# Attention maximum pass: the maximum of two key pieces from a difference, its positive part and a fused add and maximum

**Profile.** The page is one execution under the profiler, slowest core; times in us unless marked ns, Lnnn a source line. Parts: engine busy times, 40 slices in busy tenths (PEclk is TensorE's granted clock), DMA queues, the critical chain, the costliest instruction groups (busy, mean ns, idle before and its releaser), DMA issues. The chain is left out here.

```text
span 2004.7 us, 30831 instructions
## 1 busy us (share of the span) xinstructions
PE 1739.2 (87%) x10621; PEld 802.4 (40%) x10621; DVE 1290.1 (64%) x3465; ACT 1019.5 (51%) x1702; POOL 183.4 (9%) x282
## 2 busy tenths in 40 slices
PE   5489999999897687799999997975899999995897
PEld 3222323232433433577777523331222222233565
DVE  2488989896494357566665333445898989946233
ACT  4247767677445553233334333342576767753442
POOL 0200000000000010000000151010000000010563
PEclk9679989899998799899999877995899999997898
DMA  3311111101100114000000000012111110025112
GB/s 118 90 48 36 41 41 46 36 28 35 46 0 0 37 58 124 23 1 1 1 1 1 1 0 0 0 40 68 45 55 45 43 50 23 23 69 167 37 42 90
DMA packets 60768, 80.77 MB, mean 40 GB/s; under 512 B 13472, under 2 KB 41688, under 8 KB 60312
## 3 DMA queue, kind: packets, MB, share of 16 engines
q1 hardware_dynamic: 57256, 72.12, 11.7%
q0 software_dynamic: 2496, 5.14, 0.9%
q10 hardware_dynamic: 864, 1.57, 0.3%
HBM read 45.56 MB, written 35.56 MB: 40 GB/s over the span
## 5 line engine op out<-in xcount | busy, mean ns | idle before, releaser
L375 ACT ACTIVATE att_probs<-att_s 128x1024 f32<-128x1024 f32 (+3 forms) x640 | 538.5, 900 | 305.1 <-PE att_s L413 194.8
L335 DVE TENSOR_REDUCE att_pmax<-att_p 128x1 f32<-128x512 f32 x768 | 484.6, 683 | 64.3 <-PE att_p L400 59.8
L400 PE MATMUL att_p<-kb,qb 64*128 64x512 bf16 (+3 forms) x1280 | 358.7, 380 | 47.0 <-DVE att_pmax L335 25.4
L432 PE MATMUL att_acc<-att_probs,vb 128*9 128x512 f32 (+3 forms) x2560 | 320.5, 555 | 0.0
L413 PE MATMUL att_s<-qb,kb 64*128 64x512 bf16 (+3 forms) x1280 | 274.3, 373 | 33.7 <-DMA qb<-att_turned 28.9
L400 PEld LDWEIGHTS att_p<-kb,qb 64*128 64x128 bf16 x1280 | 97.2, 95 | 410.6 <-DVE att_pmax L335 228.5
L334 DVE CUSTOM_DVE_ANT_0 att_masked<-att_p,consts 128x128 bf16<-128x128 f32 (+3 forms) x512 | 232.4, 485 | 38.2 <-PE att_p L400 36.9
L1220 ACT ACTIVATE moa_probs<-moa_s_ps,moa_negmax 128x512 f32<-128x512 f32 x128 | 87.9, 697 | 201.2 <-DVE moa_negmax L1190 201.2
L1161 PE MATMUL moa_acc<-moa_turned,values 128*128 128x128 f32 x1024 | 142.2, 282 | 4.7 <-DVE moa_turned L1180 3.0
L1139 PE MATMUL moa_s_ps<-keys,queries 128*128 128x512 f32 (+3 forms) x352 | 126.3, 483 | 16.1 <-PEq L1032 14.3
L1161 PEld LDWEIGHTS moa_acc<-moa_turned,values 128*128 128x128 f32 x1024 | 124.0, 191 | 31.2 <-DVE moa_turned L1180 25.4
(11 more groups left out here) (312 smaller groups left out, 2333.1 us busy)
## 6 DMA issues: line engine op xcount, KB each, us to landing
o_parts<-att_o_sb SPq DMA_DIRECT2D x62, 256.0 KB, 2.5
band<-near_band SPq DMA_DIRECT2D x8, 512.0 KB, 4.3
exp_w_sb<-in_L_ffn_w SPq DMA_DIRECT2D x4, 1024.0 KB, 10.1
att_strips<-o_parts SPq DMA_DIRECT2D x12, 256.0 KB, 3.4
near<-band SPq DMA_DIRECT2D x16, 192.0 KB, 3.8
kb<-k_rows SPq DMA_DIRECT2D x28, 96.0 KB
qb<-q_rows SPq DMA_DIRECT2D x28, 96.0 KB
choice_rows<-in_empty_rows SPq DMA_DIRECT2D x1, 2515.5 KB, 10.2
```

Source lines behind the costliest of these rows:

```text
L335: else: dve.tensor_reduce(place, p1[:, bank, 0:w], AX.X, ALU.max).then_inc(s_free, 1)
L375: act.activation(probs[:, x%N_PROBS, :, 0:w], s2[:, x%2, :, 0:w], ACT.Exp).then_inc(s_exp, 1)
L400: mm = pe.matmul(p1[:, bank, 0:w], qb[head(h), u, i*P:(i+1)*P], kb[head(h), u, k0:k0+w], start=True, stop=True)
L432: mm = pe.matmul(acc[strip:strip+HD+1, f:QB], vb[:, 2*n+h, t, :], probs[:, e%N_PROBS, h, 0:w], start=(t == 0 or (t == 1 and b > 0)), stop= ...
```

**Old kernel.**

| | before |
|---|---|
| median of 3 runs | 2009.16 us |
| profiled execution's own time, its span | 2006.54 us, 2004.7 us |
| busy, of the span: TensorE (PE) | 1739.2 us, 87% |
| VectorE (DVE) | 1290.1 us, 64% |
| ScalarE (ACT) | 1019.5 us, 51% |
| GpSimd (POOL) | 183.4 us, 9% |
| 200 to 250 us, in the first attention: PE, DVE, ACT | 48.41, 46.81, 38.09 us of 50 |
| 1500 to 1550 us, in the second: PE, DVE, ACT | 45.05, 43.80, 33.53 us of 50 |

**Computes.**

```python
q, k, v = (qkv[0], qkv[1], qkv[2])            # 16 heads x 2048 x 8
scores = jnp.einsum('bhqd,bhkd->bhqk', q, k) / np.sqrt(HD).astype(np.float32)
causal = jnp.triu(jnp.ones((s, s), dtype=bool), 1)
scores = jnp.where(causal[None, None], -jnp.inf, scores)
attn_w = jax.nn.softmax(scores, axis=-1)
attn = jnp.einsum('bhqk,bhkd->bhqd', attn_w, v)
```

**Modification.** In chunk 3 of the pairs 1 to 7 the first two full pieces of each row tile and head, A (keys 0 to 511) and B (keys 512 to 1023), are folded. TensorE writes A - B into one bank, as two matmuls that accumulate, the second with negated queries; ScalarE writes the positive part of it to `risen`; TensorE writes B into another bank; VectorE adds the two and takes the maximum of the sum in one instruction, as max(A, B) = B + max(A - B, 0). GpSimd negates the queries 1024 to 2047 of a pair. The bank of a difference is freed by ScalarE. The model that orders the work has the new steps, so the order changes too.

```diff
+FOLDED_CHUNKS = ((3,), (3,))
+FOLDED = {(n, c) for n in range(1, N_PAIR) for c in FOLDED_CHUNKS[n%2]}
+N_RELU = 4
+def role(x):
+    n, c, i, k0, w, h = PIECES[x]
+    if (n, c) not in FOLDED or k0 >= 2*QB: return "alone"
+    return ("difference", "base")[k0//QB]
...
-            pe = start+0.24*w+15+60*(k0+w == P*(i+1))
-            vector = max(vector, pe+HOP)+115+1.042*w
-            freed.append(vector)
+            what, diagonal = role(piece), k0+w == P*(i+1)
+            pe = start+0.24*w*(1+(what == "difference"))+15
+            if what == "difference":
+                scalar = max(scalar, pe+HOP)+110+0.833*w
+                relus.append(scalar)
+                freed.append(scalar)
+                scalar_order.append(("relu", piece))
+            else:
+                vector = max(vector, pe+HOP, relus[relu_of(piece)]+HOP if what == "base" else 0)+115+1.042*w+80*(diagonal or what == "base")
+                freed.append(vector)
...
+            def negate(n):
+                last = [x for x in DIFFERENCES if PIECES[x][0] == n-2]
+                if last: pool.wait_ge(s_item, RING_NO["piece", last[-1]]+1)
+                head_rows.await_pair(pool, n)
+                pool.tensor_scalar(negated[:, n%2, :], qb[:, n%3, NEGATED_FROM:S], -1.0, None, ALU.mult).then_inc(s_negated, 1)
...
+                if at in FREED_BY_ACT: continue
...
+                        if folded: dve.wait_ge(s_relu, relu_of(x)+1)
+                        other = risen[:, relu_of(x)%N_RELU, :] if folded else c.causal[:, QB-w:QB]
+                        dve.tensor_tensor_reduce(masked[:, m%3, 0:w], p1[:, bank, 0:w], other, 1.0, NEG, ALU.add, ALU.max, accum_out=place).then_inc(s_free, 1)
...
+                elif kind == "relu":
+                    at, j = RING_NO["piece", x], RELU_NO[x]
+                    act.wait_ge(s_item, at+1)
+                    if j >= N_RELU:
+                        n, b, i, k0, w, h = PIECES[DIFFERENCES[j-N_RELU]]
+                        act.wait_ge(s_free, FREE_COUNT[RING_NO["piece", PIECE_NO[n, b, i, QB, QB, h]]])
+                    act.activation(risen[:, j%N_RELU, :], p1[:, at%P1_BANKS, :], ACT.Relu).then_inc(s_relu, 1)
...
-                mm = pe.matmul(p1[:, bank, 0:w], qb[head(h), u, i*P:(i+1)*P], kb[head(h), u, k0:k0+w], start=True, stop=True)
+                fold = role(x) == "difference"
+                mm = pe.matmul(p1[:, bank, 0:w], qb[head(h), u, i*P:(i+1)*P], kb[head(h), u, k0:k0+w], start=True, stop=not fold)
+                if fold:
+                    pe.wait_ge(s_negated, n)
+                    mm = pe.matmul(p1[:, bank, :], negated[head(h), n%2, i*P-NEGATED_FROM:(i+1)*P-NEGATED_FROM], kb[head(h), u, k0+QB:k0+2*QB], start=False, stop=True)
```

More of the change, by code:

```diff
@@ L76, with relu_of @@
 PAIR_ENDS = {LAST_UNIT[CHUNKS[4*n+3]]: n for n in range(N_PAIR)}
+FOLDED = {(n, c) for n in range(1, N_PAIR) for c in FOLDED_CHUNKS[n%2]}
[4 more added lines that the diff above has]
+    return ("difference", "base")[k0//QB]
+DIFFERENCES = [x for x in range(len(PIECES)) if role(x) == "difference"]
+RELU_NO = {x: j for j, x in enumerate(DIFFERENCES)}
+PIECE_NO = {p: x for x, p in enumerate(PIECES)}
+def relu_of(x):
+    n, c, i, k0, w, h = PIECES[x]
+    return RELU_NO[PIECE_NO[n, c, i, 0, QB, h]]
+NEGATED_FROM = 2*QB
 PIECES_A_PAIR = len(PIECES)//N_PAIR
@@ L92, in order_of_work @@
     freed, split, rows, scored, exps, summed, copied, due = [], {}, {}, [], [], [], {}, []
+    relus = []
     tensor_order, scalar_order = [], []
@@ L162 @@
 N_RING = len(RING_ORDER)
+FREED_BY_ACT = {RING_NO["piece", x]: j for x, j in RELU_NO.items()}
+FREE_COUNT = [at+1-sum(a <= at for a in FREED_BY_ACT) for at in range(N_RING)]
 FINAL = chunk_order(N_PAIR-1)
@@ L217, in load, with await_pair @@
         elif not self.same: sp.dma_start(self.kb[const, u, :], self.k_const(2*n+h)).then_inc(self.s_load[u], 16)
+    def await_pair(self, engine, n):
+        engine.wait_ge(self.s_load[n%3], self.n_load*(n//3+(n%3 > 0)))
     def await_chunk(self, pe, n, b):
@@ L223, in await_chunk @@
             if b < 3: pe.wait_ge(self.s_first[r], 16*12)
-        elif b == chunk_order(n)[0]: pe.wait_ge(self.s_load[n%3], self.n_load*(n//3+(n%3 > 0)))
+        elif b == chunk_order(n)[0]: self.await_pair(pe, n)
 def attention(nc, tag, c, head_rows, vb, o_dram, weights, v_bias, out_bias, ctx_out, gain, base, dst, pick_segment):
@@ L242, in attention @@
         masked = sb("masked", [P, 3, QB], BF16)
+        risen = sb("risen", [P, N_RELU, QB])
+        negated = sb("negated", [P, 2, S-NEGATED_FROM], BF16)
         zeros = sb("zeros", [P, QB], BF16)
@@ L253, in attention @@
         s_zero = sem("buffers_zeroed"); s_item = sem("p1_filled"); s_free = sem("p1_read")
-        s_nm = sem("negmax_ready"); s_split = sem("negmax_split")
+        s_relu = sem("differences_cut"); s_negated = sem("queries_negated"); s_nm = sem("negmax_ready"); s_split = sem("negmax_split")
         s_rows = [sem(f"max_rows{i}") for i in range(2)]
@@ L274, in max_rows @@
                 if k >= 2: sp.wait_ge(s_rows[k%2], 32*(k//2))
-                sp.wait_ge(s_free, RING_NO["turn", k]+1)
+                sp.wait_ge(s_free, FREE_COUNT[RING_NO["turn", k]])
                 for h in range(2):
@@ L305, in _ @@
             pool.memset(zeros[:], 0.0).then_inc(s_zero, 1)
+            def negate(n):
[3 more added lines that the diff above has]
+                pool.tensor_scalar(negated[:, n%2, :], qb[:, n%3, NEGATED_FROM:S], -1.0, None, ALU.mult).then_inc(s_negated, 1)
             for k in range(len(CHUNKS)):
+                if k%4 == 3 and k+1 < len(CHUNKS): negate(k//4+1)
                 pool.wait_ge(s_nm, k+1)
@@ L320, in _ @@
             dve.tensor_tensor(bias[:, :], p1[:, 2, 0:1], out_bias, ALU.add).then_inc(s_bias, 1)
-            diagonal = []
+            dumped = []
+            begun = set()
             for kind, x in RING_ORDER:
                 at = RING_NO[kind, x]; bank = at%P1_BANKS
+                if at in FREED_BY_ACT: continue
                 dve.wait_ge(s_item, at+1)
@@ L327, in _ @@
                     k = CHUNK_NO[n, b]
-                    if k >= 2 and FIRST_PIECE[n, b] == x: dve.wait_ge(s_nm, k-1)
+                    if k >= 2 and k not in begun: dve.wait_ge(s_nm, k-1)
+                    begun.add(k)
                     place = pmax[:, k%2, h, i-4*b, k0//QB:k0//QB+1]
[L330 to L334, removed]
+                    diagonal, folded = k0+w == P*(i+1), role(x) == "base"
+                    if diagonal or folded:
+                        m = len(dumped)
+                        if m >= 3: dve.wait_ge(s_free, FREE_COUNT[dumped[m-3]])
+                        dumped.append(at)
+                        if folded: dve.wait_ge(s_relu, relu_of(x)+1)
+                        other = risen[:, relu_of(x)%N_RELU, :] if folded else c.causal[:, QB-w:QB]
+                        dve.tensor_tensor_reduce(masked[:, m%3, 0:w], p1[:, bank, 0:w], other, 1.0, NEG, ALU.add, ALU.max, accum_out=place).then_inc(s_free, 1)
                     else: dve.tensor_reduce(place, p1[:, bank, 0:w], AX.X, ALU.max).then_inc(s_free, 1)
                     if LAST_PIECE[n, b] == x:
-                        dve.wait_ge(s_free, at+1)
+                        dve.wait_ge(s_free, FREE_COUNT[at])
                         if k >= 2: dve.wait_ge(s_split, 2*(k-1))
-                        dve.tensor_reduce(negmax[:, k%2, :, :], pmax[:, k%2, :, :, 0:b+1], AX.X, ALU.max, negate=True).then_inc(s_nm, 1)
+                        dve.tensor_reduce(negmax[:, k%2, :, :], pmax[:, k%2, :, :, ((n, b) in FOLDED):b+1], AX.X, ALU.max, negate=True).then_inc(s_nm, 1)
                 else:
@@ L392, in room @@
             def room(at):
-                if at >= P1_BANKS: pe.wait_ge(s_free, at+1-P1_BANKS)
+                last = at-P1_BANKS
+                if last in FREED_BY_ACT: pe.wait_ge(s_relu, FREED_BY_ACT[last]+1)
+                elif last >= 0: pe.wait_ge(s_free, FREE_COUNT[last])
             def piece(x, at):
@@ L435, in widen @@
             def widen(j):
-                if j == 0: pe.wait_ge(s_free, N_RING)
+                if j == 0: pe.wait_ge(s_free, FREE_COUNT[N_RING-1])
                 pe.wait_ge(s_inv, j+1)
```

**Predicted.** The prediction took VectorE to set the pace where the change acts, with TensorE's matmuls overlapping and room on ScalarE. It summed 2009 - 67 (VectorE's relief) + 34 (bubbles) = 1976 us, range 1945 to 2010 us.

**After the run.** The edit cost 1.6% of the run time.

The changed kernel takes 2050.07 us (median; 2029.13 to 2060.41) against 2009.18 us before: ratio 1.0159, 95% interval 1.0113 to 1.0205.

The account below looks back on a forecast made before the run.

Parts of the forecast that it names:

- VectorE sets the pace where the change acts: In the 5 us slices of one head pair VectorE is busy 4.36 to 4.83 us; TensorE looks as busy, but its matmuls overlap.
- VectorE is relieved of 67 us, 76 for the maxima less 9 for the read of the accumulator: 112 maxima of 683 ns leave VectorE, 76 us; base pieces with an 82 ns accumulator read give 9 us back.
- ScalarE has room, its work for a pair then nearly equals VectorE's: ScalarE, busy 4.25 us of 5 in the fuller slices, takes 112 activations of about 605 ns, 68 us.
- TensorE's 112 added matmuls fit into its waits: 112 more matmuls on TensorE, 0.3 us each at most, 34 us, fit mostly into its waits.
- A bubble of 0.6 us in each of 56 row tiles, 34 us: VectorE's base piece waits for the positive part, which comes behind an exponential of about 1 us on in-order ScalarE; 34 us lost.
- its rival: Positive parts queue behind exponentials and hold banks; VectorE idles 1.5 us per tile, 84 us against 67: 2026 us; slower: chance 0.16.
- The stall at a pair's change stays as it is: At a pair's change, where VectorE is busy for 2.06 us of 5 at clock 0.50, the stall stays unchanged.

**Why the prediction was wrong.**

The prediction was 1976 us (1945 to 2010), 33 us faster; the median was 2050.07 us against 2009.18 us, and compared like with like the kernel became some 20 us slower (2029.13 against 2009.16 us). Step by step:

- *VectorE sets the pace where the change acts.* Right for the kernel before: with the first piece left out altogether, and nothing put in its place, the kernel took 1943.56 us, 65 us less, and the stretch in which the pieces of the folded chunk are reduced (the folded stretch) 14.8 us instead of 18.8 to 19.8; with all the added work put back on TensorE and ScalarE, but outside the ring, it was no longer (15.0 us).
- *VectorE is relieved of 67 us, 76 for the maxima less 9 for the read of the accumulator.* About right. In the folded stretch of one pair its busy time fell from 18.40 to 14.23 us, 58 us over 14 such stretches. The 683 ns that the profile lists for one reduction isn't its step: in the kernel before 105 of them kept VectorE busy for 66.1 us, 0.63 us each, so that 112 are 71 us and not 76. The Trainium skill, "Perfetto Trace Analysis", "DVE / Act Engine Instruction", says that the listed time ends with the acknowledged write, while the next instruction may begin to fetch its data before that. The trace agrees, with 0.63 us of busy time for 0.68 us listed.
- *ScalarE has room, its work for a pair then nearly equals VectorE's.* This was an average over a pair. All 8 positive parts of a pair fall into the folded stretch, where 17 of its 40 exponentials lie too. There ScalarE went from 14.97 us of 18.7 to 17.96 us of 20.5, well over VectorE's 14.23 us, and in the next stretch it had 9.40 us of 14.7. With the positive parts cut to 32 columns the folded stretch was 1.25 us shorter, 18 us in all.
- *TensorE's 112 added matmuls fit into its waits.* Half right: with the second matmul left out the folded stretch was 0.8 us shorter, 11 us in all. TensorE looks busy in every one of these kernels: with the first piece left out it was busy for 14.71 of 14.8 us of the folded stretch, and still took 16 matmuls of 512 columns more per pair with the whole pair no longer (44.4 against 45.2 us), so its busy time couldn't tell how much room there was. The Trainium skill, "Trainium Kernel Development and Optimization", "Performance Expectations", calls matmul busy time a bad metric for how close a kernel is to roofline, because matmuls are pipelined; these traces agree that it is no measure of room.
- *A bubble of 0.6 us in each of 56 row tiles, 34 us.* This is the step that failed. VectorE's idle time in a folded stretch went from 0.8 to 6.5 us, 5.7 us for 4 row tiles, 1.4 us each, 80 us in all, where the prediction had 34 us; and the reason was another one. The prediction took the late positive part as a small loss and named 1.5 us a tile only as its rival, with 2026 us, near the 2029 us measured. The size was that of the rival. Of its mechanism (positive parts queue behind exponentials and hold banks) the queue wasn't the cause: without VectorE's wait for the positive part the stretch stayed at 20.4 to 21.1 us, and with the base piece put behind four others, so that every positive part was in time, it took 20.2 to 20.6 us. The banks were part of it, but not because ScalarE gives them back late: given back by VectorE the stretch was the same.
- *The stall at a pair's change stays as it is.* Nearly: the three shorter stretches of a pair, where nothing was folded, went from 29.5 to 30.6 us together, 1.1 us a pair that the sum didn't have. With all the old work done in the new order they took 30.1 us.

The main cause is the place that a difference takes in the ring of three banks, together with the fixed order of work that was planned around it; the work on the difference comes second. With the places kept but nearly all the added engine time taken away the folded stretch still took 18.4 to 18.8 us, whether ScalarE or VectorE gave the bank back; with all the added time on TensorE and ScalarE but no places, in the order planned for that, it took 15.0 us, and the kernel 1936.91 us (ratio 0.9635). In plain words: the ring is VectorE's stock of work for the times in which TensorE does something else, a product with the values of about 1 us above all. Differences are no work for VectorE, but take places of the stock: where one or two of the three latest entries ahead of a product are differences, VectorE runs dry, and TensorE, whose queue is in order, can't lay a later piece ahead of the product even when a bank is empty.

Of the 20.8 us of a changed stretch (mean of even and odd pairs), 15.0 us are what it takes without places, 3.6 us (50 us over 14 stretches) are the places and their order, and 2.2 us (31 us) the engine time inside that order: ScalarE's 1.25 us and the second matmul's 0.8 us, measured one by one, make most of it. The whole kernel adds up the same way: VectorE's relief alone -65 us (1943.56 against 2008.11), the places with their order 52 us (to 12 us less than before, 1998.63 against 2011.02), and the engine time 32 us (to the 20 us more that were measured). The new order has a share of its own: with all the old work done in the new order the kernel took 2015.59 us against 2008.11, slower by 0.42% (0.20 to 0.64%).

Open is how much of the 3.6 us is the place at run time and how much the order that the planning model made for kernels with such places. The traces point to the order for the larger part: with the places alone, freed by VectorE, 0.7 us of its 3.7 us of idle time in a folded stretch ended with a piece whose bank had just come free, and 2.9 us with a piece or a turned maximum that TensorE's order had behind other work (1.5 and 2.9 us with ScalarE freeing the bank). But the order also differs in the second pass, with 17 of 40 exponentials in the folded stretch against 11 in the kernel without places, and a kernel with the new order and no places wasn't run.

**What to carry to other kernels.**

Before a handful of work is moved from the busiest engine to others, count what it takes of shared buffers, not only of engine time: a ring of three that feeds an engine is its stock, and an entry that the engine doesn't work on shortens the stock by a third, at run time and in an order planned ahead. Look at the room of the other engines in the very stretch where the work will land, and at how a fixed order spreads the rest of their work over the stretches; an average over a period isn't room. When a wait that ended last is taken away and the time stays, as here (2023 against 2029 us without VectorE's wait), the wait was a symptom.

**What the runs showed of the hardware that wasn't expected.**

- VectorE's fused add and maximum of a PSUM and an SBUF operand of 512 columns was listed at 690 ns, the plain maximum of one PSUM operand at 683 ns: the second operand cost 7 ns. A read of the accumulator of 83 ns, which overlaps in part, comes behind it.
- GpSimd's negation of 128x1024 bf16 took 2.77 us, 14 times, 39 us in all. TensorE waited for it 6 times, 1.1 us in total.
- ScalarE's positive part of 512 columns took 611 ns from PSUM and 651 ns from a table in SBUF.
